# Attention on the first feed-forward result, with the novelty verdict read later

### Which function is being tuned?

```python
x = x + _L0_xattn_ref(_layernorm(x), ctx)            # softmax attention
x = x + _L0_ffn_ref(_layernorm(x), Wm, Wp, Wc1, Wc2) # up to three steps, see below
x = x + _L1_xattn_ref(_layernorm(x), ctx, ctx, mask, wq, wk, wv, gamma, beta, dense_w, dense_b)
x = x + _L1_ffn_ref(_layernorm(x), gate_w, ...)      # experts

# _L0_ffn_ref
def step(carry, _):
    xc, active, history, done = carry
    h = relu(einsum('btc,fc->btf', xc, Wm) * active[:, None, :])
    x_new = einsum('btf,cf->btc', h, Wp)
    ck = relu(x_new.mean(axis=1) @ Wc1.T) @ Wc2.T               # 1536 logits
    new_mask = _topk_mask(ck, 512)
    combined = clip(history + new_mask, 0, 1)
    novelty = (combined - history).sum(axis=1).mean() / 512
    done_next = done | (novelty < 0.7)                           # the verdict
    return (where(done, xc, x_new), where(done, active, new_mask), ...)

# _L1_xattn_ref
qh = heads(_layernorm(q @ wq) * gamma + beta)                    # kh, vh alike from the context
q_prime, k_prime = relu(qh) + 1e-6, (relu(kh) + 1e-6) * mask
kv = einsum('bhnd,bhne->bhde', k_prime, vh)
z = 1 / (einsum('bhnd,bhd->bhn', q_prime, k_prime.sum(axis=-2)) + 1e-6)
att = einsum('bhnd,bhde,bhn->bhne', q_prime, kv, z)
out = _layernorm(att.reshape(bsz, -1, 128) @ dense_w + dense_b) * gamma + beta
```

### Which lines change?

The third layer norm (`k` = 2) of the first half is interleaved with the second half of the feed-forward step. The attention then goes on, with `x_next_step` (x plus the first step's result), up to the dense product, ahead of the branch; layer norm 4 before its VectorE part too. VectorE's work for the verdict comes after `attended`. Behind the branch `onward` begins with adding to `x`; `further` computes the attention anew, with semaphores of its own (`again`). Scratch buffers and banks are laid out anew, `e_wout` is loaded after the add to `x` (it was after the first query), and the `keep_busy` products change from 6, 14, 8, 1, 6 and 18 to 3 and 14.

```diff
-FFN_BANKS = (0, 1, 2, 4)
+FFN_BANKS = (0, 1, 2)
-KV_CUTS = (0, 15, 18, 21, 24, 29, 32, 36, 42, 46, TILES)
+KV_CUTS = (0, 15, 18, 21, 24, 30, 36, 44, TILES)
...
@@ SyncE
-            sp.wait_ge(q_set, 1)
+            sp.wait_ge(x_based, NH)
             sp.dma_start(ew_out, t["e_wout"]).then_inc(out_in, 16)
...
@@ ScalarE
+            for f in range(FT0):
+                raised(0, FT0, 0, 0, f)
+            lowered(0, 0)
+            raised(0, FT0, 0, 1, 0)
+            raised(0, FT0, 0, 1, 1)
+            ln_squares(2, 0)
+            raised(0, FT0, 0, 1, 2)
+            raised(0, FT0, 0, 1, 3)
+            ln_root(2, 0)
+            ln_root_square(2, 0)
+            lowered(0, 1)
+            ln_squares(2, 1)
+            ln_squares(3, 0)
+            ln_root(2, 1)
+            ln_root_square(2, 1)
+            ln_root(3, 0)
+            ln_root_square(3, 0)
+            ln_squares(3, 1)
+            ln_root(3, 1)
+            ln_root_square(3, 1)
+            att_inverse(0, first, link)
             copy_logits(0)
-            layer_norm(2, 4, 0, eps5)
+            att_inverse(1, first, link)
+            regroup(first, link)
             act.wait_ge(verdict, 1)
...
@@ VectorE
-            dve.wait_ge(consts, 7)
-            logits(0, link)
-            below_max(link, 0, TOPK)
-            tied_in_tile(link)
-            for f in range(FT):
-                in_front_of_first(f, link)
-                if f == FT - 1:
-                    layer_norm(2, 4, 0, eps5, y, halves=(0,))
...
+            dve.wait_ge(xn_done, 1)
+            add_ahead(0)
+            ln_scaled(2, 0)
+            ln_error(2, 0)
+            dve.wait_ge(xn_done, 2)
+            add_ahead(1)
+            ln_refined(2, 0)
+            pool_up(0, link)
+            sum_heads()
             dve.wait_ge(bias_ready, 1)
-            v.tensor_copy(dense_bc[:], ps[:, 1, 0:1]).then_inc(bias_set, 1)
+            v.tensor_copy(dense_bc[:], ps[:, 6, 1:2]).then_inc(bias_set, 1)
+            spread_r1(0)
+            layer_norm(2, 1)
+            for j in range(NH):
+                queries(j, first, link)
+            for j in range(NH):
+                attended(j, first, link)
+            dve.wait_ge(consts, 7)
+            logits_max(0, link)
+            copy_turned(first)
+            own_logits(0, link)
+            below_max(link, 0, TOPK)
+            tied_in_tile(link)
+            for f in range(FT):
+                in_front_of_first(f, link)
+            dve.wait_ge(ranks_ready, 1)
+            link(v.tensor_scalar(tie_out, ps[:, 3, :], TOPK - 0.5, None, ALU.is_ge, ALU.add, accum_out=fresh[:]))
+            v.tensor_scalar(go_on[:], fresh[:], NOVEL * TOPK, None, ALU.is_ge).then_inc(verdict, 1)
             dve.wait_ge(verdict, 1)
...
             nc.switch_bb("dve_onward", parent=fork)
             for j in range(NH):
-                v.tensor_tensor(x[:, half(j)], x[:, half(j)], xn[:, half(j)], ALU.add).then_inc(x_next, 1)
...
-            link(v.tensor_scalar(x[:], x[:], beta_c[:], None, ALU.add))
+                v.scalar_tensor_tensor(x[:, half(j)], x[:, half(j)], beta_c[:], xn[:, half(j)], ALU.add, ALU.add).then_inc(x_based, 1)
             for j in range(NH):
-                layer_norm(4, 4, 6, eps6, y, bias=dense_bc, halves=(j,))
+                layer_norm(4, j)
...
@@ TensorE
-            ffn_step(0, y, FT0, 0)
-            choose(0)
...
+            raise_tile(y, FT0, 0, 1, 0)
+            raise_tile(y, FT0, 0, 1, 1)
+            lower_tile(0, FT0, 0, 1, 0)
+            pe.wait_ge(first["x_ahead"], 1)
+            centre(2, 0, x_next_step)
+            raise_tile(y, FT0, 0, 1, 2)
+            lower_tile(0, FT0, 0, 1, 1)
+            raise_tile(y, FT0, 0, 1, 3)
+            variance(2, 0)
+            lower_tile(0, FT0, 0, 1, 2)
+            lower_tile(0, FT0, 0, 1, 3)
+            pe.wait_ge(kv_relu, 2)
+            add_kv(4)
+            add_kv(5)
+            add_kv(6)
+            pe.wait_ge(first["x_ahead"], 2)
+            centre(2, 1, x_next_step)
+            query_product(0, first)
+            one(ps[:, 6, 1:2], center[:], dense_b[:], bias_ready)
+            first_layer(0)
+            variance(2, 1)
+            add_kv(7)
+            variance(3, 0)
+            second_layer(0)
+            query_product(1, first)
+            variance(3, 1)
+            for j in range(NH):
+                attend(j, first)
+            pe.wait_ge(ck_copied, FULL // HALF)
+            turn(0, first)
+            logit_columns(0)
+            keep_busy(3, 3)
+            pe.wait_ge(first["turned_act"], 2)
+            turn(1, first)
+            group(0, first)
+            pe.wait_ge(first["turned_act"], 4)
+            pe.wait_ge(first["turned_dve"], 1)
+            group(1, first)
             pe.wait_ge(tied, 1)
-            mm(ps[:, 7, :], ones_r[:], tie, start=True, stop=False)
+            mm(ps[:, 3, :], ones_r[:], tie, start=True, stop=False)
             for f in range(FT):
                 pe.wait_ge(front_set, f + 1)
-                ins = mm(ps[:, 7, :], ones_r[:], in_front[f], start=False, stop=(f == FT - 1))
+                ins = mm(ps[:, 3, :], ones_r[:], in_front[f], start=False, stop=(f == FT - 1))
             ins.then_inc(ranks_ready, 1)
-            add_kv(7)
-            keep_busy(2, 6)
+            pe.wait_ge(bias_set, 2)
+            dense(first)
+            keep_busy(2, 14)
             pe.wait_ge(verdict, 1)
...
```

More of the change, by code:

```diff
@@ L67 @@
 LN_EXP_SET = 6
+LN_BANKS = (((0, 1), (2, 3)), ((4, 6), (5, 7)), ((4, 5), (0, 1)), ((4, 5), (0, 1)), ((4, 6), (5, 7)), ((0, 2), (1, 3)))
+ATT_BANKS = ((4, 5), (0, 1))
 UNDERFLOW = -87.3
@@ L194, in build @@
         xn = e_sum
-        q = e_sum
+        q = view(c_in, 0, [P, L])
         att = view(z, 0, [P, L])
-        turned = [view(z, L + j * HEADS * P, [P, HEADS * P])[0:NB] for j in range(NH)]
+        att_a, att_r = ln_scratch(3)
+        turned = [view(z, 3 * L + j * HEADS * P, [P, HEADS * P])[0:NB] for j in range(NH)]
         h_e = e[:].rearrange("p b (n c) -> p (b n) c", c=HALF)
@@ L244, in build, with steps_of, counted @@
         ln_start = sem("ln_start")
-        again = [sem(f"again_{step}") for step in ("mid", "sqd", "var", "rst", "out", "start")]
         ln_main = [ln_mid, ln_sqd, ln_var, ln_rst, ln_out, ln_start]
+        def steps_of(prefix, ln):
+            names = ("x_ahead", "q_set", "att_ready", "att_num", "att_inv", "att_set", "turned_ready", "turned_act", "turned_dve",
+                     "grouped", "att_in")
+            return {"ln": ln, **{name: sem(prefix + name) for name in names}}
+        first = steps_of("", ln_main)
+        again = steps_of("again_", [sem(f"again_{step}") for step in ("mid", "sqd", "var", "rst", "out", "start")])
+        def counted(k, way):
+            return NH * k if way is first else NH * (k - 2)
         y_high = sem("y_high")
@@ new lines, in ln_squares, with ln_root @@
+            def ln_squares(k, j, way=first):
+                mid, n = LN_BANKS[k][j][0], counted(k, way) + j + 1
+                act.wait_ge(way["ln"][0], n)
+                sq = ln_scratch(k)[0][:, half(j)]
+                if k == 4:
+                    a.activation(sq, ps[:, mid, :], ACT.Square, bias=dense_bc[:]).then_inc(way["ln"][1], 1)
+                else:
+                    a.activation(sq, ps[:, mid, :], ACT.Square).then_inc(way["ln"][1], 1)
+            def ln_root(k, j, way=first, link=link):
+                var, n = LN_BANKS[k][j][1], counted(k, way) + j + 1
+                act.wait_ge(way["ln"][2], n)
+                r = ln_scratch(k)[1][:, half(j)]
+                link(a.activation(r, ps[:, var, :], ACT.Ln, bias=(eps6 if k in (3, 4) else eps5)[:]))
+                a.activation(r, r, ACT.Exp, scale=-0.5).then_inc(way["ln"][5], 1)
@@ new lines, in ln_root_square, with ln_together, ln_apart @@
+            def ln_root_square(k, j, way=first):
+                ln_sq, ln_r = ln_scratch(k)
+                act.wait_ge(way["ln"][5], counted(k, way) + j + 1)
+                a.activation(ln_sq[:, half(j)], ln_r[:, half(j)], ACT.Square).then_inc(way["ln"][3], 1)
+            def ln_together(k):
+                for j in range(NH):
+                    ln_squares(k, j)
+                for j in range(NH):
+                    ln_root(k, j)
+                    ln_root_square(k, j)
+            def ln_apart(k):
+                ln_squares(k, 0)
+                ln_root(k, 0)
+                ln_squares(k, 1)
+                ln_root_square(k, 0)
+                ln_root(k, 1)
+                ln_root_square(k, 1)
@@ L694, in _ @@
                 a.activation(ln_r[:, half(j)], ln_r[:, half(j)], ACT.Exp, scale=-1.0).then_inc(den_inv, 1)
-            layer_norm(1, 4, 6, eps5)
-            def ffn_step(k, tiles, base):
-                for j in range(NH):
[L701 to L708, removed]
+            ln_apart(1)
@@ new lines, in raised, with lowered @@
+            def raised(k, tiles, base, j, f):
```

(234 more changed lines are left out.)

155 lines of the change are left out of this document (38 added, 117 removed).

### Where does the old version spend its time?

One profiled execution on the slowest core, in us unless ns is written; L12 is line 12 of the kernel. 1 busy time (PEld: TensorE's weight loads), 2 busy tenths in 40 slices (PEclk: granted clock), 3 DMA queues, 4 the chain that ended last, 5 costly groups with the idle time before them and its releaser, 6 DMA issues.

```text
span 364.2 us, 5398 instructions
## 1 busy us (share of the span) xinstructions
PE 349.0 (96%) x1497; PEld 254.6 (70%) x1497; DVE 272.0 (75%) x457; ACT 238.2 (65%) x575; POOL 121.2 (33%) x112
## 2 busy tenths in 40 slices
PE   8999999999999999999999999999999799899995
PEld 5778778757888888888888886735576475667662
DVE  3899999978888888988988989831697715673233
ACT  3998898988877877878778866453254526653120
POOL 5423122207427437388647260000000000005761
PEclk9999999999999999999999999999699989999999
DMA  4121121750302305304303000000002000009901
GB/s 133 36 75 37 36 72 40 244 210 10 108 26 82 108 0 173 108 12 161 108 0 108 14 0 3 0 0 3 0 0 60 6 0 0 1 9 226 229 8 61
DMA packets 10602, 22.82 MB, mean 63 GB/s; under 512 B 2084, under 2 KB 3240, under 8 KB 10584
## 3 DMA queue, kind: packets, MB, share of 16 engines
q1 hardware_dynamic: 10144, 22.44, 20.6%
q10 hardware_dynamic: 440, 0.16, 0.2%
HBM read 15.32 MB, written 0.59 MB: 44 GB/s over the span
## 4 chain that ended last, share of the span: by engine, by line
PE 82%; ACT 10%; DVE 4%; issue 2%; ACTq 0%; DVEq 0%; POOL 0%; POOLq 0%
PE ps L1087 14%; PE ps L1213 7%; PE ps L1214 6%; PE ps L1208 6%; PE ps L1206 6%; PE ps L1207 6%; PE ps L1215 6%; PE ps L1394 4%; PE ps L1141 4%; PE ps L1130 4%; ACT junk L623 3%; PE ps L1244 3%; PE ps L1271 2%; PE ps L1375 2%; PE ps L1373 2%
## 5 line engine op out<-in xcount | busy, mean ns | idle before, releaser
L856 DVE TENSOR_TENSOR e_lo<-ps,e_hi 128x512 fp32r<-128x512 f32 (+1 forms) x102 | 70.0, 686 | 17.1 <-ACT ps L677 17.1
L676 ACT ACTIVATE e_hi<-ps 128x512 fp32r<-128x512 f32 (+1 forms) x102 | 60.7, 595 | 28.8 <-PE ps L1208 28.3
L859 DVE TENSOR_TENSOR e_sum<-ps,e_sum 128x512 f32<-128x512 f32 (+1 forms) x102 | 69.5, 681 | 0.0
L835 DVE TENSOR_REDUCE pmax<-ps 128x1 f32<-128x640 f32 (+1 forms) x80 | 61.9, 821 | 2.0 <-PE ps L1141 1.6
L677 ACT ACTIVATE ps<-ps 128x512 f32<-128x512 f32 (+1 forms) x102 | 60.9, 597 | 0.0
L526 POOL TENSOR_TENSOR e<-z 128x512 f32<-128x512 f32 x15 | 19.1, 1289 | 120.9 <-DMA z<-share_rows 115.5
L1141 PE MATMUL ps<-c_hi,y_hi 128*128 (+2 forms) x160 | 48.8, 386 | 3.8 <-ACT c_hi L596 2.3
L1208 PE MATMUL ps<-y_hi,w_lo 128*128 128x512 f32 x102 | 40.7, 399 | 0.0
L1206 PE MATMUL ps<-y_hi,w_hi 128*128 128x512 f32 x102 | 40.4, 396 | 0.0
L1207 PE MATMUL ps<-y_lo,w_hi 128*128 128x512 f32 x102 | 40.2, 394 | 0.0
L1213 PE MATMUL ps<-e_hi,cn_hi 128*128 128x512 f32 x100 | 39.7, 397 | 0.3 <-DVE e_lo L856 0.2
(11 more groups left out here) (232 smaller groups left out, 651.3 us busy)
## 6 DMA issues: line engine op xcount, KB each, us to landing
z<-share_rows SPq DMA_DIRECT2D x16, 256.0 KB, 7.8
c_in<-in_ctxT SPq DMA_DIRECT2D x10, 320.0 KB, 2.9
w_hi<-c_hi SPq DMA_DIRECT2D x10, 320.0 KB, 2.5
w_lo<-c_lo SPq DMA_DIRECT2D x10, 320.0 KB, 3.1
c_in<-in_ctx SPq DMA_DIRECT2D x10, 320.0 KB, 3.4
wm<-in_wmT SPq DMA_DIRECT2D x1, 768.0 KB, 4.3
wp<-in_wpT SPq DMA_DIRECT2D x1, 768.0 KB, 5.9
e<-in_e_win SPq DMA_DIRECT2D x1, 576.0 KB, 4.0
```

Of the source, the lines that this page charges most:

```text
L676: a.activation(e_hi[rows, buf, half(j)], bank, ACT.Exp)
L835: v.tensor_reduce(pmax[:, group, m:m + 1], ps[:, bank:bank + 2, 0:width], AX_XY, ALU.max)\
L856: v.tensor_tensor(e_lo[rows, buf, half(j)], bank, e_hi[rows, buf, half(j)].bitcast(F32), ALU.subtract).then_inc(p_ready, 1)
L859: v.tensor_tensor(e_sum[rows, half(j)], bank, e_sum[rows, half(j)], ALU.add)\
```

### How long did it take before?

| | before |
|---|---|
| median of 3 runs | 368.18 us (364.65 to 368.2) |
| profiled execution, its own time | 365.91 us |
| its span | 364.2 us |
| granted TensorE clock, mean | 0.986 |
| TensorE busy | 349.0 us (96%) |
| VectorE busy | 272.0 us (75%) |
| ScalarE busy | 238.2 us (65%) |
| chain that ended last | PE 82%, ACT 10%, DVE 4%, issue 2% |

### What was predicted before the run?

VectorE's own in-order queue was taken to set the end. Waits -16.7 and savings about -2.0, against +2.0, +3.5, +3.0 and +2.0, gave -8.2, from 368.2 to 360.0 us, expected between 356.0 and 365.0.

### Faster or slower?

Change in run time: -1.1%.

| | before | changed |
|---|---|---|
| median of 6 runs each | 365.71 us (361.74 to 368.2) | 360.54 us (359.04 to 361.68) |
| ratio, 95% interval | | 0.9886 (0.9842 to 0.993) |
| profiled execution, its own time | 365.91 us | 360.56 us |
| its span | 364.2 us | 358.7 us |
| granted TensorE clock, mean | 0.986 | 0.979 |

A forecast was written before the change was run, and what follows sets the result against it.

The forecast's parts named there:

- the overlap: Between first feed-forward step and last attention layer norm: verdict counting and attention fill each other's VectorE holes instead of running serially.
- The four long waits: VectorE's waits of 2.08, 1.90, 2.55 and 10.17 us between feed-forward step and post-dense scaling all go: -16.7 us.
- The delay of the feed-forward step: Two more products inside the feed-forward step delay its end by about 2.0 us, at 1.12 us per such product.
- Behind the verdict: Dense product waits behind the ranks; 5.4 us from its start to scaling, some 2.4 covered by verdict and adds: +3.0.
- The savings: On VectorE, two scalings done early and two adds to x made one save about 2.0 us.
- The wait for the key-value sum: VectorE must wait for this sum, now behind about four TensorE products: 3.5 us, an estimate.
- a low TensorE clock: With padding products taken out, 2.0 us more allowed, since four dense records at 3.03 us showed a partly low clock.
- The other side: VectorE still waits for every attention product and transposition, counting comes on top: about 373 us; slower by over 1%: 0.06.

### Why was the prediction right in direction and too large in size?

**The cause of the gain is the overlap, as forecast.** The forecast said that verdict and attention each left VectorE holes that the other could fill. The counting for the verdict now runs while TensorE and ScalarE turn and regroup the heads. With everything else kept but the counting put ahead of the regrouping, the stretch from the end of layer norm 1 to VectorE's scaling of layer norm 4 went from 58.26 to 68.43 us; it had been 64.01 before the change. So the overlap is worth about 10.2 us, and the rest of the change costs 4.4 us: together the 5.75 us that the trace shows, and most of the 5.2 us (365.71 to 360.54) between the medians. Up to 1.55 of the 10.2 us go with TensorE's clock: the way from the start of the dense product to the scaling took 5.90 us with the counting first, at a clock of about 0.70 of 2.4 GHz, and 4.35 in the changed kernel, at 1.00.

**The time itself was met by luck.** The forecast took 8.2 us off 368.2, the median of three runs, and got 360.0; the measured 360.54 is 5.2 us off 365.71, the median of six. A start 2.5 us too high and a gain 3.0 us too large cancelled.

**The four long waits.** The forecast took off 16.7 us for four waits of VectorE. They went from 2.08, 1.90, 2.55 and 10.17 us to 0, 0, 0.79 and 1.11: 14.8 us gone, 1.9 less than forecast. The 1.11 us that are left stand behind the verdict and have a term of their own below.

**The delay of the feed-forward step.** Two added products were put at 2.0 us. The step's second result came 12.52 us after layer norm 1 before, and 14.32 after: 1.8 us.

**Behind the verdict.** 3.0 us were allowed for the dense product and its root, beyond what the verdict and the adds to `x` cover. VectorE waited 1.11 us there, and 0.73 around the branch. The four dense records took 1.88 us where they had taken 3.03, and from their start to the scaling were 4.35 us, not 5.4; the clock was 1.00.

**The savings.** 2.0 us were put down for early scalings and merged adds. VectorE's busy time in the stretch fell by 0.73 us (31.17 to 30.44), the adds from 2.02 to 1.41. Left out of the sum were six short waits of VectorE before the change, 0.24 to 1.60 us each and 3.45 us in all, which went as well; one of 0.64 us, for the rank sums, is new.

**What was mis-sized: TensorE's chain through the second half of the columns.** Two terms failed. The wait for the key-value sum was put at 3.5 us, and it was 6.32. And 2.0 us were allowed for a low TensorE clock, where VectorE waited 4.75 us for layer norm 3 of the second half. Together these waits are 5.6 us longer than the two terms, more than the whole miss; the terms that came out better made up for part of it.

In the first, the forecast had counted about four products ahead of the key-value sum. They took 3.04 us (256.86 to 259.90). A block of 40 short records for the sum, 4.63 us, stood ahead of them and held VectorE for another 1.53 us (255.33 to 256.86), and the last 14 records of the sum took 1.73. Yet leaving the block out gained 0.52 us in all: TensorE then idled 2.06 us, and its next two products took 2.01 and 1.85 us in place of 1.02 each.

In the second, the granted clock stood at 0.50 (1.2 of 2.4 GHz) from 267.0 to 273.3 us, after TensorE had waited 0.88 us for the logits' input and while it waited 0.69 us more for a square. Query product and mean took 2.08 and 2.07 us there, against 1.02 each in the first half. Part of this wait is not the clock but a queue, for which the forecast had no term: with the second logit layer (three products) moved from ahead of the query product to behind the first half of the attention, the product stayed at 2.07 us, but the wait fell from 4.75 to 3.15 us and the stretch by 0.81. With 18 padding products, which nothing reads, in the waits that this left, the clock read 1.00 there, the product took 1.02 us, the wait fell to 1.27 us and the stretch by another 2.72, to 54.73 us; the kernel took 357.9 us, 0.9802 (0.9767 to 0.9836) of before. So the low clock in these waits cost 2.72 us, where 2.0 were allowed for all of it, and the rank sums still ran at 0.64 (284.3 to 289.0). The change had cut the padding from 53 products to 17 in this part.

The Trainium skill's page "TensorE: Matmul & The Clock Gate", section "What's actually happening", has the engine throttled by default and released by activity. These traces agree where the waits are concerned: 0.50 where it waited between products, 1.00 with the waits filled. From 288.2 to 293.1 us the clock read 0.65 although TensorE was busy throughout, and why is open.

**The other side** was put at 373 us (its terms add up to 373.7), should VectorE have waited through the attention as before with the counting on top. With the overlap taken out the kernel took 371.47 us, and VectorE waited 4.02 and 8.16 us for the transpositions and the root again. So that was the right alternative; the overlap decided against it.

### What carries over to other kernels?

When two serial stages use one in-order engine, look for the long waits of that engine in one and the independent work of the other: here counting and regrouping one after the other cost 10.2 us more than side by side. Then follow the other engines through the reordered part, since their new waits can have a price of their own: on TensorE waits of 2.06 and 2.99 us were followed by products that took about twice as long, while behind one of 1.32 us they were fast (1.13 us). When padding products are taken out because their old waits are gone, look where the new waits are and try padding there, all of them and not one: six products in one wait gained 0.37 us, 18 in two waits, with the second logit layer moved first, another 2.72.

### What did the runs show that was not expected?

- Taking work away from TensorE can gain next to nothing: without 4.63 us of key-value products the stretch fell by 0.52 us, since the two products that followed the new wait of 2.06 us went from 1.02 to 2.01 and 1.85 us.
- Filling one wait moved the low clock and did not remove it: six padding products ahead of the second logit layer made the query product fast (2.08 to 1.13 us) and the attention's product for the second half slow (1.13 to 1.82 us), and 1.56 us won became 0.37 at layer norm 4.
- The clock also fell while TensorE was busy throughout, behind the small 32x32 transpositions: in the changed kernel it was busy for all of 288.2 to 293.1 us at a clock of 0.65. No run changed this alone, so the cause is open.
